# The opening loads of a macaron block: one issuing engine or two

## The chip, the cores and the metric

The kernel runs on all 8 cores of one Trainium2 chip. Each core works on its own data and no core waits for another. A core has a TensorE (matrix products), a VectorE, a ScalarE, a GpSimd and a SyncE (SP), each with its own instruction stream; they meet through semaphores. DMA engines, 16 to a core, move data between HBM and the on-chip memory; a load is issued by an engine's instruction stream and raises a semaphore by 16 when it has landed. The metric is the device time of the slowest core in microseconds (us). Lower is better.

## The reference

x has 4 batches of 1024 tokens with 128 features. The block is a macaron: a half-weighted FFN, an attention, a half-weighted FFN again, each on a layer norm of x.

```python
x = x + 0.5 * ffn(layernorm(x), Wc, bc, W1, b1, W2, b2)
x = x + attn(layernorm(x), gamma, w_q, w_kv, null_kv, q_scale, k_scale, w_out)
x = x + 0.5 * ffn(layernorm(x), Wc, bc, W1, b1, W2, b2)

# ffn: tokens in groups of 32; each of 32 experts x 4 sets takes one token of a group
logits = einsum('bntd,des->bntes', grouped, Wc) + bc + tie
perm = (logits == max(logits, axis=-3))
permuted = einsum('bntd,bntes->bnesd', grouped, perm)
inner = relu(einsum('bnesd,esdf->bnesf', permuted, W1) + b1)
result = einsum('bnesd,bntes->bntd', einsum('bnesf,esdf->bnesd', inner, W2) + b2, perm)

# attn: 16 heads of 64, cosine similarity x 8, two null keys, ALiBi, causal mask, softmax
```

All arithmetic is in fp32.

## The kernel before, in words

Two cores share a batch. A core takes every second group of 32 tokens as its own, and holds in `x` its 4 tiles of 128 own tokens and after them the 4 tiles of the other core (TILES = 8, OWN = 4). The first FFN (`f1_`) and the keys run over all 8 tiles, the queries and the second FFN (`f2_`) over the 4 own ones. `build` calls `ffn`, `attention` and `ffn` one after the other; each is a block in which every engine has one written order of work, and at whose end all engines meet.

`ffn` takes tokens in two parts of `tiles / 2`. VectorE waits for x (`take_tokens`, L1156), takes the statistics (L70, L74) and the reciprocal root (`rsqrt`), and makes z (L335, one instruction per tile). ScalarE first writes zeros into the two `taken` buffers (L298), then rounds each part of z to `zh` (L301) and copies its transpose from PSUM to `zT` (L303). TensorE first multiplies the identity with itself (`keep_clock`, L82), then transposes both parts of z (L201) and only then starts the logits (L208), for which it waits for the loads of Wc and bc (L205). VectorE adds bias and tie (L345) and finds the chosen token of each group (L349, L353); TensorE transposes that (L214), ScalarE and VectorE spread it into `taken` (L283), and TensorE gathers the tokens by products with the high and the low part of z (L223, L224), which both engines copy to `G` (L292). Then come 256 products with W1 (L248, `w1[:, NS * e + s, :]` against the tokens of one expert and set), for which TensorE waits once, for G and for W1, b1, W2 and b2 (L243). VectorE adds b1 (L371), ScalarE takes the relu (L316), and 64 products with W2 follow (L237), to which VectorE adds b2 (L364). Each result is put back to its token (L269, L322, L376, L258, L380).

The opening has a dictionary of functions that hook into the first FFN. `load` (L1088) is the whole program of SP there: x in one load, then Wc and bc, then nine small loads of the attention (gamma, q_scale and k_scale in two layouts, the null keys twice), then W1, b1, W2, b2, the distances to the null keys, w_out, the projections, the distance table and the transposed w_q, all issued by SP one after the other, without a wait between them. `vector_later` (L1141) waits for the nine small loads behind z, `gpsimd_later` (L1116) makes constants of the attention and waits for the distances to the null keys (L1127), and `scalar_later` (L1158) rounds the projections to their high part behind the relu (L1165).

Of the kernel before, what the change touches and what calls it, by code (L numbers as in the profile page):

```python
# [20 lines left out]
P = 128  # L21
# [63 lines left out]
def ffn(nc, x, tiles, ident, tie, weights, loaded, pre, opening=None):  # L85

    wc, bcol, w1, b1, w2, b2 = weights
# [20 lines left out]
    with ExitStack() as ctx:  # L108
# [64 lines left out]
        if opening:  # L173
            @block.sync
            def _(sp):
                opening["sync"](sp)
# [99 lines left out]
        def place(ops, eng, q, of, done):  # L276

            eng.wait_ge(perm_full, q + 1)
            chosen = ps[BANKS[q][0][2]]
            copy = {"act": nc.scalar.copy, "dve": nc.vector.tensor_copy}[ops]  # L280
            for g in of:
                rows = slice(GROUP * g, GROUP * g + GROUP)
                ins = copy(taken[q][rows, :, g, :], chosen[rows, 0:SIZE * P].rearrange("p (t e) -> p t e", t=SIZE))  # L283
            ins.then_inc(done, 1)

        def keep_tokens(ops, eng, q, of):

            copy = {"act": nc.scalar.copy, "dve": nc.vector.tensor_copy}[ops]
            for t in of:
                eng.wait_ge(g_full, SIZE * q + t + 1)  # L290
                n = (SIZE * q + t) * PER
                copy(G[:, :, n:n + PER], ps[BANKS[q][1][t]][:, :].rearrange("p (g e) -> p e g", g=PER)).then_inc(g_kept, 1)  # L292

        @block.scalar
        def _(act):
            act.wait_ge(zero_made, 1)
            for q in range(PARTS):
                nc.scalar.copy(taken[q][:, :, :, :].rearrange("p t g e -> p (t g) e"), zero[:, :].unsqueeze(1).to_broadcast([P, SIZE * PER, P])).then_inc(taken_zeroed, 1)  # L298
            for q in range(PARTS):
                act.wait_ge(z_ready, q + 1)  # L300
                nc.scalar.copy(zh[:, part(q), :], z[:, part(q), :]).then_inc(z_high, 1)  # L301
                act.wait_ge(zT_full, q + 1)
                nc.scalar.copy(zT[:, columns(q)], ps[BANKS[q][0][0]][:, 0:SIZE * P]).then_inc(zT_ready, 1)  # L303
            act.wait_ge(taken_zeroed, PARTS)
            for q in range(PARTS):
                place("act", act, q, range(PER // 2), taken_by_act)
            for q in range(PARTS):
                keep_tokens("act", act, q, range(0, SIZE, 2))
            act.wait_ge(hb_zeroed, 1)
            for j in range(INNER_STEPS):  # L310

                act.wait_ge(raw_ready, j + 1)
                mine = slice(INNER * j, INNER * j + INNER)
                for s in range(NS):
                    rows = slice(F * s, F * s + F)
                    ins = nc.scalar.activation(hb[rows, mine, s, :], raw[rows, mine, :], ACT.Relu)  # L316
                ins.then_inc(h_ready, 1)
            if opening:
                opening["scalar_later"](act)
            for i in range(0, tiles, 2):  # L320
                act.wait_ge(rt_full, i + 1)
                nc.scalar.copy(Rt[:, i, :, :], ps[i % 4][:, :].rearrange("p (g d) -> p g d", g=PER)).then_inc(rt_by[0], 1)  # L322
# [698 lines left out]
def build(nc, d, out):  # L1021
    N, DM = d["x"].shape
    TILES = N // P
    OWN = TILES // 2
    ES, NE = d["b2"].shape[1], d["b1"].shape[1]
    HP = d["w_out"].shape[1]
    HEADS, NULLS, DH = d["null_kv"].shape
    ROWS = HEADS * NULLS
    GROUP = NE
    with ExitStack() as ctx:  # L1030
        sb = lambda n, s, t=F32: ctx.enter_context(nc.sbuf_tensor(n, s, t))
        sem = lambda n: nc.alloc_semaphore(n)
        x = sb("x", [P, TILES, P])
# [3 lines left out]
        wc = sb("wc", [P, ES])  # L1037
        bcol = sb("bcol", [P, 1])
        w1 = sb("w1", [P, ES, P // (ES // NE)])
        b1 = sb("b1", [P, NE])  # L1040
        w2 = sb("w2", [P, NE, P])
        b2 = sb("b2", [P, ES])
        gcol = sb("gcol", [P, 1])
        qs = sb("qs", [P, DH])
        ks = sb("ks", [P, DH])
        qs_col = sb("qs_col", [P, 1])
        ks_col = sb("ks_col", [P, 1])
        nk = sb("nk", [ROWS, 2, DH])
# [4 lines left out]
        null_dist = sb("null_dist", [P, OWN, 2])  # L1053
# [14 lines left out]
        x_loaded = sem("x_loaded")  # L1068
        choice_loaded = sem("choice_loaded")
        experts_loaded = sem("experts_loaded")  # L1070
        small_loaded = sem("small_loaded")
        null_loaded = sem("null_loaded")
        attention_loaded = sem("attention_loaded")
        qkv_loaded = sem("qkv_loaded")
# [11 lines left out]
        slopes = [start * start ** i for i in range(HEADS)]  # L1086

        def load(sp):  # L1088
            sp.dma_start(x[:, :, :], d["x"].rearrange("(t p) d -> p t d", p=P)).then_inc(x_loaded, 16)
            for to, name in ((wc, "Wc"), (bcol, "bc")):  # L1090
                sp.dma_start(to[:], d[name]).then_inc(choice_loaded, 16)
            sp.dma_start(gcol[:, :], d["gamma"].unsqueeze(1)).then_inc(small_loaded, 16)
            sp.dma_start(qs[:, :], d["q_scale"].unsqueeze(0).to_broadcast([P, DH])).then_inc(small_loaded, 16)
            sp.dma_start(ks[:, :], d["k_scale"].unsqueeze(0).to_broadcast([P, DH])).then_inc(small_loaded, 16)
            for k in range(2):
                sp.dma_start(nk[:, k, :], d["null_kv"].rearrange("h c d -> (h c) d")).then_inc(small_loaded, 16)
                sp.dma_start(qs_col[DH * k:DH * k + DH, :], d["q_scale"].unsqueeze(1)).then_inc(small_loaded, 16)
                sp.dma_start(ks_col[DH * k:DH * k + DH, :], d["k_scale"].unsqueeze(1)).then_inc(small_loaded, 16)
            for to, name in ((w1, "W1"), (b1, "b1"), (w2, "W2"), (b2, "b2")):
                sp.dma_start(to[:], d[name]).then_inc(experts_loaded, 16)  # L1100
            sp.dma_start(null_dist[:, :, :], d["null_dist"]).then_inc(null_loaded, 16)
            sp.dma_start(wo[:, :, :], d["w_out"]).then_inc(attention_loaded, 16)
            sp.dma_start(w_all[:, :, :, :], d["w_qkv"]).then_inc(qkv_loaded, 16)
            sp.dma_start(dist[:, :], d["dist"]).then_inc(attention_loaded, 16)
            sp.dma_start(wqT[:, :, :], d["w_qT"]).then_inc(attention_loaded, 16)

            sp.wait_ge(attention_loaded, 3 * 16)

        def make_constants(pool):

            nc.gpsimd.iota(tie_i[:, :], [[0, 4 * P // GROUP], [1, GROUP]], base=0, channel_multiplier=0).then_inc(iota_done, 1)
            nc.gpsimd.memset(ident[:, :], 0.0).then_inc(ident_zero, 1)
            pool.wait_ge(ident_zero, 1)
            nc.gpsimd.affine_select(out=ident[:, :], in_=ident[:, :], compare_op=ALU.not_equal, fill=1.0, base=0, pattern=[[-1, P]], channel_multiplier=1).then_inc(ident_made, 1)  # L1114
# [38 lines left out]
        def take_tokens(dve):  # L1153
            dve.wait_ge(iota_done, 1)
            nc.vector.tensor_scalar(tie[:, :], tie_i[:, :], 1e-6 / (GROUP - 1), None, ALU.mult)
            dve.wait_ge(x_loaded, 16)  # L1156

        def split_high(act):  # L1158

# [5 lines left out]
            nc.scalar.copy(wh[:, :, :, :], w_all[:, :, :, :]).then_inc(qkv_high, 1)  # L1165

        opening = {
            "scalar_later": split_high,
            "sync": load,
            "gpsimd": make_constants,  # L1170
            "gpsimd_later": make_attention_constants,
            "tensor": lambda pe: pe.wait_ge(ident_made, 1),
            "vector": take_tokens,
            "vector_later": square_null_keys,
        }
# [77 lines left out]
```

## Time and profile before

| | us |
|---|---|
| median of 3 runs (lowest to highest) | 284.13 (284.04 to 284.23) |
| profiled execution | 283.86 |
| span of its slowest core (core 3) | 282.1 |
| span of its fastest core | 274.9 |
| around the span | 1.76 |

| engine, core 3 | busy us | share of the span |
|---|---|---|
| TensorE products | 241.8 | 86% |
| TensorE weight loads | 212.2 | 75% |
| VectorE | 197.3 | 70% |
| ScalarE | 160.9 | 57% |
| GpSimd | 103.5 | 37% |

The profile is one execution, times count from the first instruction of a core. A timeline row gives start, duration, engine, line, operation, what is written and read, and the number of instructions merged into the row; in brackets stands how long the engine was idle before it, and what released it. Where that is "issue", the engine waited for nothing that the profile shows. PEclk is the granted clock of TensorE as a share of its upper level.

### The profile page before, as it was taken

The page shows a single profiled execution, that of the slowest core. Times are in us where ns is not written, and L with a number is a line of the kernel's source. Part 1 is how long each engine was busy: PE and PEld are TensorE (multiplying, and loading weights), DVE is VectorE, ACT ScalarE, POOL GpSimd, SP SyncE. Part 2 cuts the span into 40 slices and gives each one's busy share as a digit, 9 for nine tenths or more (in the row PEclk, how much of TensorE's full clock was granted, in tenths as well). Part 3 has the DMA queues.
Part 4 walks back from the last instruction along what each step waited for, and adds up shares of the span by engine and source line. Part 5 has one row for each costly group of instructions (what it writes and reads, how often), then busy time and mean ns, then how long its engine had stood idle before and what let it go on. Part 6 is the DMA issues. An engine that isn't in the chain of part 4 may idle for free. (4 is left out here: it accounts for less than half of the span.)

```text
span 282.1 us, 7285 instructions; the slowest of 8 cores (274.9 to 282.1 us)
## 1 busy us (share of the span) xinstructions
PE 241.8 (86%) x2727; PEld 212.2 (75%) x2727; DVE 197.3 (70%) x540; ACT 160.9 (57%) x398; POOL 103.5 (37%) x267
## 2 busy tenths in 40 slices
PE   6487378978757999999999999999999978597794
PEld 6355378677745888988988989889889877386682
DVE  2758138478768868989899799798997781537253
ACT  7116292304262895958959959679588572223601
POOL 6141617311073644647537446365370000210000
PEclk9869859979975899999999999999999999569799
DMA  4799800000000000000000000000000000000001
GB/s 94 190 304 297 297 6 0 2 1 0 2 1 0 0 2 2 1 2 5 0 2 2 0 5 0 2 3 0 2 3 0 2 0 2 0 3 0 6 0 41
DMA packets 4100, 9.05 MB, mean 32 GB/s; under 512 B 1504, under 2 KB 3296, under 8 KB 3680
## 3 DMA queue, kind: packets, MB, share of 16 engines
q1 hardware_dynamic: 4064, 8.58, 10.3%
q8 instruction: 22, 0.36, 0.5%
q14 instruction: 14, 0.11, 0.1%
HBM read 8.31 MB, written 0.26 MB: 30 GB/s over the span
## 5 line engine op out<-in xcount | busy, mean ns | idle before, releaser
L830 ACT ACTIVATE a_prob<-a_prob,a_neg_max 128x1024 f32<-128x1024 f32 (+3 forms) x64 | 52.7, 826 | 28.1 <-DVE a_neg_max L923 28.1
L923 DVE CUSTOM_DVE_ANT_0 a_prob<-a_ring,dist,a_null_min 128x512 f32<-128x512 f32 (+1 forms) x64 | 44.6, 735 | 6.7 <-PE a_ring L706 6.7
L714 PE MATMUL a_ring<-ident,a_prob 128*128 128x128 f32 x320 | 41.1, 276 | 1.6 <-DVE a_probT L909 1.6
L714 PEld LDWEIGHTS a_ring<-ident,a_prob 128*128 128x128 f32 x320 | 35.7, 142 | 5.5 <-issue 3.2
L732 PEld LDWEIGHTS a_outT<-a_probT,a_v 128*64 128x64 f32 x640 | 34.8, 137 | 2.6 <-issue 2.6
L732 PE MATMUL a_outT<-a_probT,a_v 128*64 128x128 f32 x640 | 36.7, 274 | 0.0
L621 POOL TENSOR_TENSOR a_square<-a_vectors 128x512 f32<-128x512 f32 x22 | 22.9, 1040 | 28.9 <-ACT a_vectors L851 26.8
L823 ACT COPY a_probT<-a_ring 128x512 f32<-128x512 f32 (+1 forms) x56 | 26.3, 563 | 8.0 <-PE a_ring L714 8.0
L760 PE MATMUL a_ring<-wh,a_xh 128*128 128x256 f32 (+2 forms) x72 | 25.2, 349 | 1.0 <-DVE a_xl L1004 1.0
L909 DVE COPY a_probT<-a_ring 128x512 f32<-128x512 f32 (+1 forms) x40 | 21.7, 577 | 5.8 <-PE a_ring L714 5.8
L597 POOL TENSOR_TENSOR a_unit<-a_vectors,a_rnorm 128x512 f32<-128x512 f32 x22 | 22.4, 1044 | 8.4 <-DVEq L976 6.9
L702 PE MATMUL a_ring<-a_kh,a_qh 64*128 64x512 f32 (+1 forms) x96 | 21.2, 435 | 3.4 <-DVE a_kl L987 1.8
L82 PEld LDWEIGHTS f_ps<-ident 128*128 128x128 f32 x116 | 17.9, 245 | 6.0 <-issue 3.6
L762 PE MATMUL a_ring<-wh,a_xl 128*128 128x256 f32 (+2 forms) x72 | 22.0, 305 | 0.0
L761 PE MATMUL a_ring<-wl,a_xh 128*128 128x256 f32 (+2 forms) x72 | 21.9, 305 | 0.0
L923 DVE CUSTOM_DVE_ANT_0 a_prob<-a_ring,dist,a_half_min 128x512 f32<-128x512 f32 (+1 forms) x32 | 20.4, 675 | 1.1 <-PE a_ring L706 1.1
L942 DVE SCALAR_TENSOR_TENSOR x<-a_ring,a_rtotal,x 128x128 f32<-128x128 f32 x64 | 17.9, 343 | 4.5 <-PE a_ring L741 4.4
L82 PE MATMUL f_ps<-ident 128*128 128x128 f32 x116 | 18.1, 329 | 3.4 <-POOL ident L1114 2.3
L237 PE MATMUL f_ps<-f_hb,w 128*128 128x128 f32 x128 | 18.6, 318 | 0.0
L704 PE MATMUL a_ring<-a_kl,a_qh 64*128 64x512 f32 (+1 forms) x96 | 18.3, 375 | 0.0
L237 PEld LDWEIGHTS f_ps<-f_hb,w 128*128 128x128 f32 x128 | 18.2, 232 | 0.1
L706 PE MATMUL a_ring<-a_kh,a_ql 64*128 64x512 f32 (+1 forms) x96 | 18.2, 374 | 0.0
(171 smaller groups left out, 482.6 us busy)
## 6 DMA issues: line engine op xcount, KB each, us to landing
w<-in_W SPq DMA_DIRECT2D x2, 2048.0 KB, 13.2
w_all<-in_w_qkv SPq DMA_DIRECT2D x1, 1728.0 KB, 22.9
x<-in_x SPq DMA_DIRECT2D x1, 512.0 KB, 5.1
wo<-in_w_out SPq DMA_DIRECT2D x1, 512.0 KB, 18.7
dist<-in_dist SPq DMA_DIRECT2D x1, 512.0 KB, 22.4
wqT<-in_w_qT SPq DMA_DIRECT2D x1, 512.0 KB, 24.3
out_x<-x SPq DMA_DIRECT2D x1, 256.0 KB, 2.4
wc<-in_Wc SPq DMA_DIRECT2D x1, 64.0 KB, 4.1
```

Source lines behind the costliest of these rows:

```text
L82: nc.tensor.matmul(out, ident[:, :], ident[:, :], start=True, stop=True)
L237: ins = nc.tensor.matmul(r_bank(j)[:, P * k:P * k + P], w2[:, e, :], h, start=True, stop=True)
L597: ops.tensor_tensor(unit[:, g, :, :, :], vectors[:, g, :, :, :], rnorm[:, g, :, :].unsqueeze(3).to_broadcast([P, 4, 2, DH]), ALU.mult).the ...
L621: nc.gpsimd.tensor_tensor(square[:, g, :, :, :], part, part, ALU.mult).then_inc(squared[g], 1)
L714: ins = nc.tensor.transpose(bank[:, P * (j % 4):P * (j % 4) + P], prob[t][:, h, P * j:P * j + P], ident[:, :])
L732: ins = nc.tensor.matmul(outT[own[h], P * t:P * t + P], v[r][:, j, own[h]], probT[t][:, h, P * j:P * j + P], start=(j == 0), stop=(j == ke ...
L760: nc.tensor.matmul(out, xh[:, c], high, start=True, stop=False)
L761: nc.tensor.matmul(out, xh[:, c], low, start=False, stop=False)
L762: ins = nc.tensor.matmul(out, xl[:, c], high, start=False, stop=True)
L823: nc.scalar.copy(probT[t][:, h, c:e], bank[:, 0:e - c]).then_inc(freed[k], 1)
L830: nc.scalar.activation(p, p, ACT.Exp, bias=neg_max[a][:, t, h:h + 1], scale=-1.0, accum_out=row_sum[a][:, t, h:h + 1]).then_inc(exp_done[t ...
L923: nc.vector.tensor_tensor_reduce(out=prob[t][:, h, first:end], in0=bank[:, 0:end - first], in1=dist[:, N - wide(t) + first:N - wide(t) + e ...
```

## The change

`load` is split. SP keeps x, now in two loads of 4 tiles each, and the large weights W1, W2, the projections, w_out, the distance table and the transposed w_q, in this order. The 14 small loads (Wc, bc, the nine of the attention, b1, b2 and the distances to the null keys) move to a new function `load_small`, which ScalarE runs at the start of its program, ahead of the zeroing of `taken`. VectorE waits for both halves of x. Sizes, layouts and semaphores of all other loads stay.

```diff
--- before.py
+++ after.py
@@ -293,6 +293,8 @@
 
         @block.scalar
         def _(act):
+            if opening:
+                opening["scalar"](act)
             act.wait_ge(zero_made, 1)
             for q in range(PARTS):
                 nc.scalar.copy(taken[q][:, :, :, :].rearrange("p t g e -> p (t g) e"), zero[:, :].unsqueeze(1).to_broadcast([P, SIZE * PER, P])).then_inc(taken_zeroed, 1)
@@ -1086,25 +1088,31 @@
         slopes = [start * start ** i for i in range(HEADS)]
 
         def load(sp):
-            sp.dma_start(x[:, :, :], d["x"].rearrange("(t p) d -> p t d", p=P)).then_inc(x_loaded, 16)
-            for to, name in ((wc, "Wc"), (bcol, "bc")):
-                sp.dma_start(to[:], d[name]).then_inc(choice_loaded, 16)
-            sp.dma_start(gcol[:, :], d["gamma"].unsqueeze(1)).then_inc(small_loaded, 16)
-            sp.dma_start(qs[:, :], d["q_scale"].unsqueeze(0).to_broadcast([P, DH])).then_inc(small_loaded, 16)
-            sp.dma_start(ks[:, :], d["k_scale"].unsqueeze(0).to_broadcast([P, DH])).then_inc(small_loaded, 16)
-            for k in range(2):
-                sp.dma_start(nk[:, k, :], d["null_kv"].rearrange("h c d -> (h c) d")).then_inc(small_loaded, 16)
-                sp.dma_start(qs_col[DH * k:DH * k + DH, :], d["q_scale"].unsqueeze(1)).then_inc(small_loaded, 16)
-                sp.dma_start(ks_col[DH * k:DH * k + DH, :], d["k_scale"].unsqueeze(1)).then_inc(small_loaded, 16)
-            for to, name in ((w1, "W1"), (b1, "b1"), (w2, "W2"), (b2, "b2")):
+            for q in range(2):
+                half = slice(OWN * q, OWN * q + OWN)
+                sp.dma_start(x[:, half, :], d["x"].rearrange("(t p) d -> p t d", p=P)[:, half, :]).then_inc(x_loaded, 16)
+            for to, name in ((w1, "W1"), (w2, "W2")):
                 sp.dma_start(to[:], d[name]).then_inc(experts_loaded, 16)
-            sp.dma_start(null_dist[:, :, :], d["null_dist"]).then_inc(null_loaded, 16)
+            sp.dma_start(w_all[:, :, :, :], d["w_qkv"]).then_inc(qkv_loaded, 16)
             sp.dma_start(wo[:, :, :], d["w_out"]).then_inc(attention_loaded, 16)
-            sp.dma_start(w_all[:, :, :, :], d["w_qkv"]).then_inc(qkv_loaded, 16)
             sp.dma_start(dist[:, :], d["dist"]).then_inc(attention_loaded, 16)
             sp.dma_start(wqT[:, :, :], d["w_qT"]).then_inc(attention_loaded, 16)
 
             sp.wait_ge(attention_loaded, 3 * 16)
+
+        def load_small(act):
+            for to, name in ((wc, "Wc"), (bcol, "bc")):
+                nc.scalar.dma_start(to[:], d[name]).then_inc(choice_loaded, 16)
+            nc.scalar.dma_start(gcol[:, :], d["gamma"].unsqueeze(1)).then_inc(small_loaded, 16)
+            nc.scalar.dma_start(qs[:, :], d["q_scale"].unsqueeze(0).to_broadcast([P, DH])).then_inc(small_loaded, 16)
+            nc.scalar.dma_start(ks[:, :], d["k_scale"].unsqueeze(0).to_broadcast([P, DH])).then_inc(small_loaded, 16)
+            for k in range(2):
+                nc.scalar.dma_start(nk[:, k, :], d["null_kv"].rearrange("h c d -> (h c) d")).then_inc(small_loaded, 16)
+                nc.scalar.dma_start(qs_col[DH * k:DH * k + DH, :], d["q_scale"].unsqueeze(1)).then_inc(small_loaded, 16)
+                nc.scalar.dma_start(ks_col[DH * k:DH * k + DH, :], d["k_scale"].unsqueeze(1)).then_inc(small_loaded, 16)
+            for to, name in ((b1, "b1"), (b2, "b2")):
+                nc.scalar.dma_start(to[:], d[name]).then_inc(experts_loaded, 16)
+            nc.scalar.dma_start(null_dist[:, :, :], d["null_dist"]).then_inc(null_loaded, 16)
 
         def make_constants(pool):
 
@@ -1153,7 +1161,7 @@
         def take_tokens(dve):
             dve.wait_ge(iota_done, 1)
             nc.vector.tensor_scalar(tie[:, :], tie_i[:, :], 1e-6 / (GROUP - 1), None, ALU.mult)
-            dve.wait_ge(x_loaded, 16)
+            dve.wait_ge(x_loaded, 2 * 16)
 
         def split_high(act):
 
@@ -1165,6 +1173,7 @@
             nc.scalar.copy(wh[:, :, :, :], w_all[:, :, :, :]).then_inc(qkv_high, 1)
 
         opening = {
+            "scalar": load_small,
             "scalar_later": split_high,
             "sync": load,
             "gpsimd": make_constants,
```

## Rows read from the trace of the kernel before

**Rows 1.** Spans and mean granted clock of two of the eight cores.
```profile
core 3: 282.1 us, clock 0.915
core 7: 279.9 us, clock 0.917
```

**Rows 2.** Timeline of VectorE, the first work on x: core 3, then core 7.
```profile
5.98 1.64 DVE L70 BATCH_NORM_STATS2 f_bn<-x 128x6 f32<-128x128 f32 x8 [3.88 <-DMA x<-in_x]
4.58 1.65 DVE L70 BATCH_NORM_STATS2 f_bn<-x 128x6 f32<-128x128 f32 x8 [2.47 <-DMA x<-in_x]
```

**Rows 3.** Timeline of TensorE, core 3, from the logits to the attention's first transposes.
```profile
15.56 3.61 PE L208 MATMUL f_ps<-f_zT,wc 128*128 128x512 f32 x4
...
26.00 0.40 PE L223 MATMUL f_ps<-f_taken,f_zh 128*128 128x512 f32 x1
...
28.80 1.25 PE L248 MATMUL f_ps<-f_G,w 128*32 128x32 f32 x120 [0.78 <-DVE f_G L292]
34.12 1.94 PE L248 MATMUL f_ps<-f_G,w 128*32 128x32 f32 x128 [4.07 <-issue]
37.84 0.34 PE L248 MATMUL f_ps<-f_G,w 128*32 128x32 f32 x8 [1.79 <-issue]
38.11 9.69 PE L237 MATMUL f_ps<-f_hb,w 128*128 128x128 f32 x64
...
57.48 0.24 PE L788 MATMUL a_outT<-ident,nkn 64*128 64x64 f32 x1 [1.06 <-PEq L108]
```

**Rows 4.** DMA: one queue (packets, MB, share), one load (KB, us to landing).
```profile
q8 instruction: 22, 0.36, 0.5%
...
b<-in_b SPq DMA_DIRECT2D x1, 64.0 KB, 16.8
```

**Rows 5.** Timeline of TensorE, core 7, the same stretch.
```profile
22.54 0.40 PE L223 MATMUL f_ps<-f_taken,f_zh 128*128 128x512 f32 x1
...
31.65 1.93 PE L248 MATMUL f_ps<-f_G,w 128*32 128x32 f32 x128 [5.04 <-issue]
35.92 0.34 PE L248 MATMUL f_ps<-f_G,w 128*32 128x32 f32 x8 [2.34 <-issue]
36.19 8.71 PE L237 MATMUL f_ps<-f_hb,w 128*128 128x128 f32 x64
...
54.59 0.24 PE L788 MATMUL a_outT<-ident,nkn 64*128 64x64 f32 x1 [1.06 <-PEq L108]
```

**Rows 6.** Timeline of TensorE, core 3, the products with W1 in the second FFN.
```profile
260.39 2.06 PE L248 MATMUL f_ps<-f_G,w 128*32 128x32 f32 x215 [0.78 <-DVE f_G L292]
264.51 0.63 PE L248 MATMUL f_ps<-f_G,w 128*32 128x32 f32 x41 [2.05 <-issue]
```

**Rows 7.** Stretches of core 3: length, busy time by engine, PEclk, DMA share, GB/s.
```profile
5.50:9.00 3.50, 3.50 (x33) 3.46 (x32) 2.58 (x18) 0.29 (x1) 0.20 (x1) 1.00 0.14 23
9.00:34.50 25.50, 14.41 (x203) 10.03 (x205) 14.87 (x36) 8.72 (x16) 9.35 (x62) 0.83 0.97 296
```

**Rows 8.** Timeline of SP, core 3: issues of loads, start and duration.
```profile
0.81 0.43 SPq L1089 DMA_DIRECT2D x<-in_x  x1
1.29 0.57 SPq L1091 DMA_DIRECT2D wc<-in_Wc  x1
...
7.47 0.57 SPq L1100 DMA_DIRECT2D w<-in_W  x1
...
9.02 0.96 SPq L1100 DMA_DIRECT2D b<-in_b  x1
```

**Rows 9.** Timeline of ScalarE, core 3, its start and the first part.
```profile
0.80 1.28 ACT L298 ACT_TABLE_LOAD   x1 [0.80 <-PEq L1243]
2.10 3.70 ACT L298 CAST f_taken<-f_zero 128x2048 fp32r<-128x2048 f32 x2
12.55 0.62 ACT L301 CAST f_zh<-f_z 128x512 fp32r<-128x512 f32 x1 [6.76 <-DVE f_z L335]
13.72 0.59 ACT L303 COPY f_zT<-f_ps 128x512 f32<-128x512 f32 x1 [0.55 <-PE f_ps L201]
```

## The prediction, made before the change was run

> **What bounds the kernel now.** The time is that of the slowest core, so I read the spans first: core 3 ends at 282.1 us and core 7 at 279.9, at granted clocks of 0.915 and 0.917 [rows 1]. The profiled execution took 283.86 us, 1.76 more than the span of core 3; the median of the runs is 284.13, 0.27 above it. The change touches loads alone, and the last of those is used in the opening, so I follow core 3 through the first FFN by the timelines.
>
> VectorE starts when x has landed, at 5.98 us on core 3 and at 4.58 on core 7 [rows 2]. From there one chain runs: statistics, z, transposes, logits (TensorE from 15.56), permutation, grouped tokens G, and the products with W1 from 28.80 [rows 3]. These 256 products, 128x32 each, don't run through. TensorE does 120 in 1.25 us, stands 4.07 us, does 128, stands 1.79, does 8 [rows 3]. The releaser of both pauses is "issue": no semaphore held it. So neither W1 nor G is late there. The pauses are 128 products apart, that is 256 instructions with the weight loads. The queue called instruction moved 22 packets with 0.36 MB [rows 4], 16.4 KB each, or 64 bytes for each of 256 instructions. I read the pauses as waits for the next block of TensorE's own program.
>
> How long does such a block take? On core 3 the block that arrived at 34.12 could be asked for when TensorE entered the block before, 128 products earlier: 120 in W1 and eight before it, at 26.00 [rows 3]. That is 8.12 us. The next was asked for at 34.12 and came at 37.84: 3.72 us. On core 7 the same two took 31.65 - 22.54 = 9.11 and 35.92 - 31.65 = 4.27 us [rows 5]. In the second FFN, with no loads under way, the border is 87 products into the 215 (260.39 + 87/215 x 2.06 = 261.22) and the block came at 264.51: 3.29 us [rows 6]. The difference lies in the load: from 9.0 to 34.5 us the DMA engines were busy 97% at 296 GB/s, and from 5.5 to 9.0 only 14% [rows 7]. The first block was fetched under that load, the second as it ran out. So the load costs the opening (4.07 + 1.79) - 2.05 = 3.8 us, and its engines stood nearly idle for 3.5 us while SP issued eleven small loads between x and W1, from 1.29 to 7.47 [rows 8].
>
> The Trainium skill (Runtime: NRT & Kernel Launch, section Instruction fetch mechanics) says that blocks of 256 instructions are refilled by the sequencer's own DMA queue while the current block runs, and that crossing a border is mostly hidden. The trace agrees on the size and not on the hiding: 4.07 us stood open. By that page the pauses would be something else and the first rival below would hold.
>
> **The change part by part.** *SP.* x takes two issues in place of one, 0.48 us apart by the step from x to the next issue [rows 8]; W1 is third, at 0.81 + 2 x 0.48 = 1.77 in place of 7.47, then W2, the projections, w_out, dist, wqT. The queue is idle no more after x. x's data are through between 5.0 and 6.0 us (it landed at 5.98), the stream of 25.5 us then ends between 30.5 and 31.5; I take 30.8 in place of 34.5.
>
> *x itself.* VectorE now waits for both halves, so no half can bring a gain, and everything behind is late by what x is late. Now the small loads come beside x in a second queue, not behind it. They are most of the 14% of 3.5 us, 0.5 us of engine time [rows 7]; and the partner core's W1 comes earlier too. Bounds: 0, and the 1.40 us between cores 7 and 3 as what a competitor of x can cost [rows 2]. I take 0.4, near the 0.5.
>
> On two queues the Trainium skill (DMA: Bandwidth & Descriptors, section Queues, rings and completion order) says that each DMA engine takes turns between the queues with work, packet by packet. No run here has shown two data queues yet; by it x would pay the small loads' share, by the old order nothing.
>
> *ScalarE.* It issues 14 loads ahead of its table load (1.28) and the zeroing of the two takers (3.70) [rows 9]. SP's eleven took 7.47 - 1.29 = 6.18 us, 0.56 each; 14 make 7.9. ScalarE is then free at 0.81 + 7.9 + 1.28 + 3.70 = 13.7 in place of 5.80. It does zh (0.62) and zT (0.59) of the first half by 14.9; before, zT came at 14.31, but the logits began only at 15.56, as TensorE had the second half's transposes ahead of them [rows 3, 9]. The second zh is done by 15.5, before the second transposes are. So on core 3 the issue is hidden with 0.66 us to spare, and is late one for one from 0.61 us per issue. On core 7, whose x landed 1.40 earlier, the logits would want zT by about 15.56 - 1.40 = 14.16: 0.7 late. Bounds per issue: the 0.43 of x and the 0.96 of the last bias load, which stood behind W1 and W2 [rows 8]; I take 0.56, eleven rows against one.
>
> *What the small loads feed.* The choice weights go first and are wanted at 15.56. Nine small ones are issued by 7.0; VectorE waits for them behind z, and stands idle for logits right after, so a us there is hidden. b1 and b2 are issued by about 8. In the kernel before, the last of the expert loads landed at 9.02 + 16.8 = 25.8 [rows 4, 8], 3.0 ahead of W1's first product; now W2 lands earlier, as nothing but x and W1 is ahead of it. GpSimd's null bias starts earlier, beside VectorE's maximum; I take nothing for it. SP's last wait ends with the stream, long before the FFN does.
>
> *The sum on core 3.* The first block is asked for at 26.00 + 0.4 = 26.4. Until 30.8 it gets 4.4/8.12 = 54% of the way, the rest at the pace of the second FFN: 0.46 x 3.29 = 1.5, so 32.3 in place of 34.12. The pause falls from 4.07 to 32.3 - 30.45 = 1.9. The next comes 3.29 later, at 35.6 in place of 37.84: 2.2 us won. The products with W2 then took 9.69 on core 3 and 8.71 on core 7 [rows 3, 5]; with less standing before them TensorE may be at the upper of its two levels sooner: between 0 and 1.0, I take 0.5. The attention starts at 57.48 - 2.7 = 54.8. From there to the end core 3 took 282.1 - 57.48 = 224.6. Span 279.4, profiled time 281.2, median about 281.4. Core 7: asked for at 22.54 + 0.4 + 0.7 = 23.6, stream over at about 29.8 (x through earlier by 1 us): 6.2/9.11 = 68%, and 0.32 x 3.29 = 1.1 gives 30.9, then 34.2 in place of 35.92. The attention starts at 52.9, and with its 279.9 - 54.59 = 225.3 it ends at 278.2. So core 3 or its like decides. The rest depends on how the clock falls in the attention; were core 3 to get core 7's 225.3, it would be 0.7 more. I say **281.3**, its own range 279.8 to 282.8.
>
> **The rivals.**
> *The pauses stay.* If they aren't the load's doing, or the stream ends no earlier as the halves and two queues slow it, the block comes 8.12 after 26.4, at 34.5, and the next 3.29 to 3.72 later: 0 to 0.4 later than now, 284.1 to 284.5, no change. For it: ends of blocks are inferred, not seen. Against: three latencies that order themselves by load on both cores.
> *The pause goes whole.* If the fetch is held only by the great rows of the projections, which now pass earlier, the first block is there by 30.45. The second is asked for at 30.45 and comes at 33.74, 4.1 earlier, and W2 runs in 8.71: 5.1 in all, **279.0**.
> *ScalarE is late: slower.* If its issues cost 0.96 with the 0.04 between them, as the last bias load did beside the stream, 14 take 14.0. ScalarE is free at 19.8, zT at 21.0, the logits 5.4 late on every core. From 0.9 each it decides. The block after the first is asked for at 35.5, and the last eight products come at 38.8, on core 7 too, where they came at 35.92. With 57.48 - 37.84 - 0.5 = 19.1 to the attention (core 3) and 225.3 behind it: 38.8 + 19.1 + 225.3 + 1.76 + 0.27 = **285.3**. For it: that row, and a stream that now starts before ScalarE is done. Against: the other eleven.
>
> **How the numbers follow.** A run of this kernel tells 0.2% (0.57 us) from no change. Forecast 0.56, the pause gone whole 0.16, the pauses stay 0.13, ScalarE late 0.15. So faster 0.72, same 0.13, slower 0.15. The range takes in the second rival down to 278.8 and the first wholly, and the slower one in part: 278.8 to 284.8.
>
> **What would show it.** On the slowest core: the DMA engines busy from about 2 us on and idle from 31; VectorE's statistics at 6.0 to 7.0; ScalarE's zeroing ending near 13.7 and the logits starting within 0.5 us of x's own shift; the first pause in W1 under 2.5 us, the second near 2; the last eight products by 36. The forecast is wrong if the first pause stays near 4 with the stream over, if the issues on ScalarE take over 0.7 each, or if the attention on some core takes over 226 us.

## The result, and the profile after

The changed kernel took 296.43 us in the median of 4 runs (294.49 to 299.4), the kernel before 284.12 beside it: 1.0467 times as long, with an interval of 1.0401 to 1.0534. The forecast of 281.3 and its range of 278.8 to 284.8 are missed, on the other side of no change. The profiled execution took 294.49 us; its slowest core is core 4, with 292.8. In some executions the cores of one die run at a lower granted clock and the time is longer; ratios are of the other executions alone, and so are not the quotients of the medians, which take in all (the profile of one_queue is of the slower kind).

Where the 12 us lie is seen first from the opening's marks, means over the eight cores from their timelines. "Squares" is VectorE's first work on the small loads (`nsq`), "logits" the end of its last addition to them (`f_L`).

| us | x landed | squares | logits | W1 starts | W2 starts | attention starts | from there to the end |
|---|---|---|---|---|---|---|---|
| before | 5.35 | 13.89 | 18.39 | 27.46 | 36.74 | 56.06 | 221.93 |
| after | 8.09 | 32.52 | 34.61 | 45.69 | 50.31 | 68.01 | 222.10 |

The attention starts 11.95 us later, and what follows it takes as long as before. Logits are 16.22 late; the way to W1 takes 2.01 more; W1 with its pauses takes 4.66 less, and W2 with what follows it 1.62 less.

VectorE of core 4, after, to be compared with [rows 2] (start, duration, line, operation; in brackets the idle time before and its releaser):

```profile
7.35 1.64 DVE L70 BATCH_NORM_STATS2 f_bn<-x 128x6 f32<-128x128 f32 x8 [5.25 <-DMA x<-in_x]
...
12.77 2.14 DVE L337 TENSOR_SCALAR f_z<-x,f_mv,f_rstd 128x128 f32<-128x128 f32 x8
32.70 0.22 DVE L1152 TENSOR_TENSOR nsq<-nk 64x64 f32<-64x64 f32 x1 [17.78 <-DMA ks_col<-in_k_scale]
...
33.38 1.41 DVE L347 SCALAR_TENSOR_TENSOR f_L<-f_ps,bcol,tie 128x512 f32<-128x512 f32 x2
```

ScalarE of the same core, to be compared with [rows 9]; the first rows are the issues that SP made before [rows 8]:

```profile
0.81 0.44 ACTq L1105 DMA_DIRECT2D wc<-in_Wc  x1
1.28 0.53 ACTq L1105 DMA_DIRECT2D bcol<-in_bc  x1
1.84 0.52 ACTq L1106 DMA_DIRECT2D gcol<-in_gamma  x1
2.39 0.45 ACTq L1107 DMA_DIRECT2D qs<-in_q_scale  x1
...
9.72 0.66 ACTq L1115 DMA_DIRECT2D null_dist<-in_null_dist  x1
10.42 1.28 ACT L300 ACT_TABLE_LOAD   x1 [10.42 <-issue]
11.71 3.70 ACT L300 CAST f_taken<-f_zero 128x2048 fp32r<-128x2048 f32 x2
```

VectorE's third row there (`nsq`) holds the loss: the engine stood 17.78 us behind z, held by the last of the nine small loads. TensorE, in its timeline of the same core, had its logits done at 20.3 and, after 2.19 us of `keep_clock`, waited for VectorE's permutation:

```profile
16.56 3.75 PE L208 MATMUL f_ps<-f_zT,wc 128*128 128x512 f32 x4 [0.47 <-ACT f_zT L305]
...
36.63 1.97 PE L214 MATMUL f_ps<-ident,f_permT 128*128 128x128 f32 x8 [14.34 <-DVE f_permT L355]
...
42.91 0.63 PE L223 MATMUL f_ps<-f_taken,f_zh 128*128 128x512 f32 x1
...
45.03 0.39 PE L223 MATMUL f_ps<-f_taken,f_zh 128*128 128x512 f32 x1
...
46.44 2.38 PE L248 MATMUL f_ps<-f_G,w 128*32 128x32 f32 x248 [0.78 <-DVE f_G L292]
51.16 0.27 PE L248 MATMUL f_ps<-f_G,w 128*32 128x32 f32 x8 [2.35 <-issue]
51.36 9.00 PE L237 MATMUL f_ps<-f_hb,w 128*128 128x128 f32 x64
```

Against [rows 3] the first pause is gone: by proportion TensorE reached product 120 near 47.6, and it went on, so its block of program had come by then. The second stayed, with 2.35. The gathers took 0.63 each until 43.7, after the 14 us in which TensorE stood, and 0.39 afterwards; the windows say why (length, busy time by engine, PEclk, DMA share, GB/s):

```profile
36.00:43.70 7.70, 6.31 (x18) 5.05 (x19) 5.19 (x8) 3.48 (x6) 4.93 (x21) 0.50 0.01 2
43.70:46.00 2.30, 1.96 (x7) 1.23 (x5) 1.14 (x3) 1.17 (x2) 0.64 (x2) 0.83 0.00 0
```

At 0.50 the granted clock is the lower of the two levels, 1.2 GHz; that is most of the 2.79 us that core 4 lost on the way from its logits to W1 (8.86 us before, 11.65 after). The DMA part of core 4's page, to be compared with [rows 4] (queues: packets, MB, share; loads: KB each, us to landing):

```profile
DMA packets 4116, 9.05 MB, mean 31 GB/s; under 512 B 1520, under 2 KB 3312, under 8 KB 3696
q1 hardware_dynamic: 2448, 8.32, 8.8%
...
q10 hardware_dynamic: 1632, 0.25, 0.5%
...
w_all<-in_w_qkv SPq DMA_DIRECT2D x1, 1728.0 KB, 25.2
...
qs<-in_q_scale ACTq DMA_DIRECT2D x1, 32.0 KB, 21.3
ks<-in_k_scale ACTq DMA_DIRECT2D x1, 32.0 KB, 24.3
...
bcol<-in_bc ACTq DMA_DIRECT2D x1, 0.5 KB, 5.8
gcol<-in_gamma ACTq DMA_DIRECT2D x1, 0.5 KB, 13.6
b<-in_b ACTq DMA_DIRECT2D x1, 16.0 KB, 23.5
```

ScalarE's queue is q10: 1632 packets with 0.25 MB. Gamma is 512 bytes and took 13.6 us. Of the 4116 packets, 4116 - 3696 = 420 have 8 KB or more: one for each of the 128 rows of W1, W2 and the projections, and the 36 instruction fetches. By this count a row of W1, 16 KB, is one packet; at 296/16 = 18.5 GB/s [rows 7] it holds a DMA engine for 0.89 us. Each engine has 24 such rows (those of the projections are 13.5 KB), and 102 packets of q10: 88 of data and, as the count fits, one per load that raises the semaphore (q1's 2448/16 = 153 come out the same way, as 144 rows and 9 loads). If the engine takes one packet from each queue in turn, gamma's 8 + 1 packets pass beside 9 rows from x's landing on, 7.35 + 9 x 0.89 = 15.4; it landed at 1.84 + 13.6 = 15.4. The next, q_scale, is due 9 x 0.89 later, at 23.4; it landed at 2.39 + 21.3 = 23.7. One row per packet is about the most that it cost: over the eight cores gamma landed 6.3 to 8.3 us behind x, q_scale 5.9 to 8.3 behind gamma, and k_scale, with nine packets too, only 2.2 to 4.7 behind q_scale. The other 39 packets of the nine, k_scale's among them, get through only as the great rows end, 2.85 + 25.2 = 28.0, and the rest of the stream by 32.

### The profile page after: what moved, and what is told of

The parts are those of the page before. It is cut to its first block and busy times, and to the rows that moved or that the text cites. A ratio compares the mean times of both kernels' runs of the same rounds, so it can differ in the third digit from the quotient of the medians.

```text
span 292.8 us, 7286 instructions; the slowest of 8 cores (287.4 to 292.8 us)
## 1 busy us (share of the span) xinstructions
PE 242.7 (83%) x2727; PEld 214.4 (73%) x2727; DVE 195.8 (67%) x540; ACT 160.8 (55%) x398; POOL 104.3 (36%) x267
## 2 busy tenths in 40 slices
DMA packets 4116, 9.05 MB, mean 31 GB/s; under 512 B 1520, under 2 KB 3312, under 8 KB 3696
## 3 DMA queue, kind: packets, MB, share of 16 engines
q1 hardware_dynamic: 2448, 8.32, 8.8%
q10 hardware_dynamic: 1632, 0.25, 0.5%
## 5 line engine op out<-in xcount | busy, mean ns | idle before, releaser
L704 PE MATMUL a_ring<-a_kh,a_qh 64*128 64x512 f32 (+1 forms) x96 | 20.4, 419 | 3.5 <-DVE a_kl L989 1.9
L82 PEld LDWEIGHTS f_ps<-ident 128*128 128x128 f32 x116 | 18.5, 251 | 5.5 <-issue 3.1
L82 PE MATMUL f_ps<-ident 128*128 128x128 f32 x116 | 18.7, 336 | 3.4 <-POOL ident L1122 2.3
L773 PE MATMUL a_ring<-ident,a_unit 128*128 128x128 f32 x96 | 15.4, 286 | 3.3 <-DVE a_unit L599 3.3
L989 DVE SCALAR_TENSOR_TENSOR a_kl<-a_ring,key_scale,a_kh 128x512 fp32r<-128x512 f32 x16 | 12.0, 750 | 8.4 <-ACT a_kh L876 8.4
## 6 DMA issues: line engine op xcount, KB each, us to landing
w_all<-in_w_qkv SPq DMA_DIRECT2D x1, 1728.0 KB, 25.2
```

The costliest lines, as they stand in the source:

```text
L82: nc.tensor.matmul(out, ident[:, :], ident[:, :], start=True, stop=True)
```

## The experiments

The theory to be tested is that of turns: a small packet of the second queue waits for one great row of the first, whatever its own size. Ratios are to the kernel before on the same chip.

**pieces.** The great loads cut by columns, in rows of 2 KB (W1, W2 in 8 loads each) and 1.5 KB (projections in 9). Bytes and order stay.

```diff
+                n = to.shape[1] // 8
+                for c in range(8):
+                    mine = slice(n * c, n * c + n)
+                    sp.dma_start(to[:, mine, :], d[name][:, mine, :]).then_inc(experts_loaded, 16)
...
+            for c in range(HP + 1):
+                sp.dma_start(w_all[:, c, :, :], d["w_qkv"][:, c, :, :]).then_inc(qkv_loaded, 16)
```

> The changed kernel, with W1, W2 and the projections loaded in pieces: 8 loads of 2 KB per partition for each of W1 and W2 in place of one of 16 KB, 9 of 1.5 KB in place of one of 13.8 KB. Bytes, queues, order and waits stay. Theory 1 (the DMA engines take turns between the two queues packet by packet, so a packet of a small load waits for one row of a large one, 0.88 us for 16 KB at 18.5 GB/s per engine): a turn now costs 0.11 us, the nine small loads land by 12, VectorE's wait for them (17.8 us after z) falls under 1 us, the time comes to 284 to 288. Theory 2 (small loads are late because the engines are full, by bytes) and theory 3 (ScalarE's descriptors stand behind those of SP's large loads): they land at 30 or later, the time stays at 293 to 298.

Measured: 286.36 us, ratio 1.0091 (1.0049 to 1.0132). Core 4's VectorE, from its timeline:

```profile
17.53 0.22 DVE L1156 TENSOR_TENSOR nsq<-nk 64x64 f32<-64x64 f32 x1 [3.84 <-DMA ks_col<-in_k_scale]
```

On the mean of the cores the squares come at 18.30 in place of 32.52, with the same bytes in the same order: neither bytes nor order held them. The size of the other queue's packets fits, but this run alone doesn't show it, as SP's 25 issues also feed the stream more slowly: from 6 to 14 us core 4's engines moved 141, then 237 GB/s, where they had moved 355 and 309. The nine were expected by 12 and VectorE's wait under 1 us; both missed. Part of what is left of the loss is ScalarE's: its issues took 0.90 us each on the mean, and TensorE waited 2.00 to 7.81 us for `zT`. On core 4:

```profile
19.16 3.75 PE L208 MATMUL f_ps<-f_zT,wc 128*128 128x512 f32 x4 [4.30 <-ACT f_zT L305]
```

**rows_4k.** The same with 4 loads for each of W1 and W2 and 3 for the projections: rows of 4 to 4.6 KB.

> The changed kernel with the large rows in pieces of 4 to 4.6 KB (4 loads each for W1 and W2, 3 for the projections): between the changed kernel (16 KB rows, the nine small loads complete at 31.1 to 33.5 us) and pieces (2 KB rows, 16.3 to 21.6). Turn-taking by packet: a turn costs 4 KB / 18.5 GB/s = 0.22 us, some 48 turns, 10.6 us from about 5 to 8 us on: VectorE goes on at 17 to 23, the last small load's latency is 9 to 15 us, 284 to 289. A rival, that what helped in pieces was the slower issue of the large loads (25 issues in place of 3) and not the length of a row: near 2 KB's 16 to 21 or below only if SP's issues alone thin the stream, else as the changed kernel, 30 or later.

Measured: 284.78 us, ratio 1.0105 (0.9993 to 1.0217), which settles nothing by itself; the trace does:

```profile
20.29 0.22 DVE L1157 TENSOR_TENSOR nsq<-nk 64x64 f32<-64x64 f32 x1 [6.47 <-DMA ks_col<-in_k_scale]
```

Rows of 16, 4 and 2 KB put the squares at 32.52, 21.83 and 18.30 (means). A thinner stream is not all of it: from 14 to 22 us core 4's engines moved more here than in the kernel after (323 and 346 GB/s against 225 and 254), and yet the nine had landed by 20.3, where there it took until 32.7. Gamma to q_scale, nine packets, took 8.3, 4.6 and 3.2 us on core 4 (7.0, 3.3 and 2.1 on the means): less with shorter rows, but not in proportion. Turns alone would make it proportional; what else a turn costs stays open.

**sp_waits.** SP waits for Wc, bc and the nine before it issues W1; ScalarE still issues everything small.

```diff
+            sp.wait_ge(choice_loaded, 2 * 16)
+            sp.wait_ge(small_loaded, 9 * 16)
             for to, name in ((w1, "W1"), (w2, "W2")):
```

> The changed kernel, but SP waits for Wc, bc and the nine small loads before it issues W1. Two issuing engines, 14 issues on ScalarE and the halves of x stay; only the meeting of small and large loads goes. Theories 1 to 3: the nine land by 10, W1 is issued at about 10 in place of 7.47 in the kernel before, the stream ends near 37 and the pauses in W1 are as before or 1 us longer: 284 to 288. A rival, that issuing on ScalarE and the late zeroing are what costs: 290 or more.

Measured: 284.35 us, ratio 0.9993 (0.9956 to 1.003). VectorE, ScalarE and the loads (KB, us to landing) of core 4:

```profile
12.73 0.21 DVE L1154 TENSOR_TENSOR nsq<-nk 64x64 f32<-64x64 f32 x1
```
```profile
8.75 1.28 ACT L300 ACT_TABLE_LOAD   x1 [8.75 <-issue]
```
```profile
b<-in_b ACTq DMA_DIRECT2D x1, 64.0 KB, 4.0
...
ks_col<-in_k_scale ACTq DMA_DIRECT2D x2, 0.2 KB, 2.8
```

Without great rows beside them the same loads land in 2.5 to 4.4 us on core 4, and VectorE doesn't wait on any core. Issuing from ScalarE costs nothing that the time shows, (8.75 - 0.81)/14 = 0.57 us per issue; 12 us of loss need the second queue *and* the great rows. The first pause in W1 is 3.18 us on the mean; with a later stream it was expected at the 3.77 of before or up to 1 us longer.

**late_square.** Of the kernel after, VectorE's wait for the nine and its squares move behind the copies to `G`.

```diff
-            if opening:
-                opening["vector_later"](dve)
...
                 keep_tokens("dve", dve, q, range(1, SIZE, 2))
+            if opening:
+                opening["vector_later"](dve)
```

> The changed kernel, with VectorE's wait for the nine small loads (and its five instructions on them) moved from before the logits to behind the copies of G. The loads land as late as in the changed kernel. Theory 1 (and 2 and 3): the front runs through, G is ready near 31, but b1 and b2 land only at 32 and hold W1's products: they start at 32 to 33 in place of 44 to 47, with no first pause, as the program block has long arrived, and a second of 2 us; 283 to 288. A rival, that the front is late by x and ScalarE: over 290.

Measured: 287.78 us, ratio 1.0133 (1.0089 to 1.0177). TensorE of core 0:

```profile
34.02 1.83 PE L248 MATMUL f_ps<-f_G,w 128*32 128x32 f32 x120 [4.63 <-DMA b<-in_b]
37.29 1.94 PE L248 MATMUL f_ps<-f_G,w 128*32 128x32 f32 x128 [1.44 <-issue]
```

The wait for the nine was most of the loss, and what is late next is b1 and b2, which stand behind them in the queue: W1 was held by them for up to 4.63 us (0.78 is usual). The expectation that the first pause is gone missed on seven of eight cores, with 1.44 to 2.59 us. On core 0 the block came at 37.29. By the prediction's rule it was asked for eight products ahead of W1, at 27.35. That makes 9.9 us, although the engines were only 51% busy from 30 to 32 us and 9% after that.

**bias_first.** late_square, with b1 and b2 issued on ScalarE right behind Wc and bc.

```diff
+            for to, name in ((b1, "b1"), (b2, "b2")):
+                nc.scalar.dma_start(to[:], d[name]).then_inc(experts_loaded, 16)
             nc.scalar.dma_start(gcol[:, :], d["gamma"].unsqueeze(1)).then_inc(small_loaded, 16)
```

> The kernel after, with VectorE's wait for the nine small loads behind the copies of G (as in the run late_square) and b1 and b2 issued on ScalarE right behind Wc and bc, ahead of the nine. Theory (a small packet of ScalarE's queue passes only once for each 16 KB row of SP's queue, so the place in the queue sets the landing): b1 takes the place that gamma had, and gamma landed near 15.4 us; b2 is eight packets per engine behind it and lands at 22 to 23; the nine land from 27 us to the end of the stream near 32. W1 then starts when G is there, 30.5 to 32.5, with less than 1 us of hold (0.78 is the usual), where late_square showed holds of up to 4.63 by b. Attention from 58.0 on the mean, ratio 1.003 to 1.012. Rival (ScalarE's queue as a whole is starved until the stream of great rows thins out, whatever the order in it): b1 and b2 land at 27 to 33 as in late_square, the holds of 1 to 4.6 us on W1 stay, ratio near late_square's 1.013.

Measured: 284.38 us, ratio 1.0061 (1.0021 to 1.0101). The page of core 4 on the loads, and its TensorE:

```profile
b<-in_b ACTq DMA_DIRECT2D x1, 64.0 KB, 18.9
...
b<-in_b ACTq DMA_DIRECT2D x1, 16.0 KB, 14.2
gcol<-in_gamma ACTq DMA_DIRECT2D x1, 0.5 KB, 23.8
```
```profile
30.66 1.25 PE L248 MATMUL f_ps<-f_G,w 128*32 128x32 f32 x120 [0.78 <-DVE f_G L292]
32.98 1.34 PE L248 MATMUL f_ps<-f_G,w 128*32 128x32 f32 x128 [1.05 <-issue]
36.43 0.27 PE L248 MATMUL f_ps<-f_G,w 128*32 128x32 f32 x8 [2.12 <-issue]
```

b1 and gamma changed places: 14.2 us for 16 KB where gamma's 512 bytes had taken 13.6, and 23.8 for gamma. The place in the queue sets the landing, the size does not. W1 is held by nothing on any core. So this is the change without its fault, and it is still 0.6% slower: x lands at 8.02 (mean), W1 starts at 30.89, 3.43 later than before; the first pause is 1.55 in place of 3.77, 2.2 less, and the attention starts at 56.62 in place of 56.06. These 0.56 us are 0.2%; where the rest of the 0.6% lies is not shown.

**halves_alone.** The kernel before with x in two loads.

```diff
-            sp.dma_start(x[:, :, :], d["x"].rearrange("(t p) d -> p t d", p=P)).then_inc(x_loaded, 16)
+            for q in range(2):
+                half = slice(OWN * q, OWN * q + OWN)
+                sp.dma_start(x[:, half, :], d["x"].rearrange("(t p) d -> p t d", p=P)[:, half, :]).then_inc(x_loaded, 16)
```

> The kernel before with x in two loads of 4 tiles and VectorE waiting for both; nothing else. Forecast's view: the second half is issued 0.5 us later but the DMA engines are the limit, x is late by 0 to 0.4 and the time is within 0.2% of before. Rival (the halves themselves cost what x lost in the changed kernel, 1.3 to 4 us): x at 6.5 or later on every core, 285 or more.

Measured: 283.39 us, ratio 1.0016 (0.9964 to 1.0067); x at 5.39 on the mean, 5.35 before. The halves cost nothing that shows; x's delay in the kernel after comes from what is loaded beside it.

**shift_blocks.** The kernel before with 12 short products in TensorE's first `keep_clock`, which move the border of its program blocks within W1.

```diff
             keep_clock(nc, ident, ps[7][:, 0:P], 15 + tiles)
+            if opening:
+                for _ in range(12):
+                    nc.tensor.matmul(ps[7][:, 0:4], ident[:, :], ident[:, 0:4], start=True, stop=True)
```

> The kernel before with 12 short products (identity against 4 columns of itself) added behind the first keep_clock, in the 3.4 us that TensorE waits for z there. No load, wait or order changes; but all later TensorE instructions move back by 48 in its program. Theory of the pauses as waits for a program block of 256 instructions: the borders in W1 move from 120 and 248 products to about 96 and 224; the block that came 8.1 us after it was asked for is asked for some 6 us earlier, so the first pause falls to 0 to 1 us and the second grows, as its block is asked for at 30 under load, to 3 to 6: the last eight products come 0 to 2 us earlier, 282 to 284.2. Rival (the pauses hang on these products, on G or W1): pauses stay at 120 and 248 of 4 and 2 us.

Measured: 283.98 us, ratio 1.0052 (1.0003 to 1.01). TensorE of core 2:

```profile
28.39 2.15 PE L251 MATMUL f_ps<-f_G,w 128*32 128x32 f32 x224 [0.78 <-DVE f_G L295]
36.14 0.66 PE L251 MATMUL f_ps<-f_G,w 128*32 128x32 f32 x32 [5.61 <-issue]
```

The borders moved from products 120 and 248 to 96 and 224, as expected, with nothing changed in the data: the pauses are the program's. At 96 there is none now on any core; the one at 224 is 4.45 to 5.61. The attention starts 1.33 earlier on the mean, yet the time is not shorter; the rest took 222.85 against 221.93.

**one_queue.** All loads on SP as before, but W1, b1, W2, b2 ahead of the nine, and the squares behind the copies to `G`, as in late_square.

```diff
+            for to, name in ((w1, "W1"), (b1, "b1"), (w2, "W2"), (b2, "b2")):
+                sp.dma_start(to[:], d[name]).then_inc(experts_loaded, 16)
             sp.dma_start(gcol[:, :], d["gamma"].unsqueeze(1)).then_inc(small_loaded, 16)
```

> The kernel before, all loads on SP in one queue, x whole; W1, b1, W2, b2 moved ahead of the nine small loads, and VectorE's wait for those moved behind the copies of G. W1 is issued at 2.4 in place of 7.47. The fetch theory of the prediction (a block of TensorE's program takes 8 to 9 us while the loads run and 3.3 without): stream over near 31, first pause 1.5 to 2.5 in place of 4.07, second 2: 280 to 282.5. Rival (the pauses are not the load's doing): pauses of 4 and 2 remain, 283.5 to 284.5.

Measured: 283.21 us, ratio 0.9942 (0.9894 to 0.999). The first pause is 2.52 on the mean, W2 starts at 36.18. The median lies above the expected 280 to 282.5.

**queue_shift.** one_queue with the 12 products of shift_blocks.

> one_queue and shift_blocks together. If both act as the theories say: the first pause 0 to 1, the second 2 to 4 as the stream ends near 31; the attention starts 2 to 3 us earlier than in the kernel before: ratio 0.985 to 0.993. If the clock in the attention decides alone: 0.994 to 1.0 as one_queue.

Measured: 282.26 us, ratio 1.0008 (0.9967 to 1.005): the earliest attention of all, 53.45, and no gain that can be told; the rest took 224.69. The one pause is 4.57 on the mean, where 2 to 4 was expected.

**big_first.** All on SP: x, Wc, bc, then everything large, then the nine and the distances to the null keys; the squares behind the additions of b1.

```diff
+            for to, name in ((w1, "W1"), (b1, "b1"), (w2, "W2"), (b2, "b2")):
+                sp.dma_start(to[:], d[name]).then_inc(experts_loaded, 16)
+            sp.dma_start(w_all[:, :, :, :], d["w_qkv"]).then_inc(qkv_loaded, 16)
+            sp.dma_start(wo[:, :, :], d["w_out"]).then_inc(attention_loaded, 16)
...
             sp.dma_start(gcol[:, :], d["gamma"].unsqueeze(1)).then_inc(small_loaded, 16)
```

> The kernel before, all loads still on SP, x whole, then Wc, bc, W1, b1, W2, b2, the projections, w_out, the distance table, the transposed w_q, and only then the nine small loads and the distances to the null keys; VectorE's work on the nine stands behind the additions of b1. Theory (SP's queue was idle for 3.5 us in before, and the pauses in W1 are fetches of program blocks that the stream holds up): x lands as in one_queue, 5.4 to 5.9 on the mean; the stream runs full from 6 us and ends near 30 instead of 33 to 34.5; nothing waits for the small loads, which land by 33; the first pause falls from a mean of 3.77 to 1.8 to 2.6, W2 starts at 35.5 to 36.3 instead of 36.74 and the attention at 54.3 to 55.3 instead of 56.06. Ratio 0.992 to 0.997. Rival 1 (the gain of the opening is taken back by a lower clock in the attention, as in the run shift_blocks): the same opening, but the rest 223 to 226 instead of 221.9, ratio 0.998 to 1.003. Rival 2 (the pause doesn't depend on the stream): first pause 3.5 to 4.5, W2 36.7 to 37.2, ratio 1.000 to 1.003.

Measured: 282.20 us, ratio 0.9953 (0.991 to 0.9995). The windows of core 4:

```profile
6.00:26.00 20.00, 14.60 (x76) 11.10 (x76) 14.38 (x45) 5.80 (x10) 4.01 (x37) 0.91 0.97 319
26.00:30.00 4.00, 3.06 (x128) 2.27 (x127) 2.47 (x4) 1.28 (x4) 0.00 (x0) 1.00 0.86 285
30.00:34.00 4.00, 1.67 (x128) 1.53 (x128) 0.85 (x2) 3.00 (x8) 0.33 (x2) 0.80 0.14 22
```

The stream is full from 6 us and over by 30, as the prediction wanted it. The first pause is 2.03 on the mean, W2 starts at 35.52, the attention at 54.52 (1.54 earlier), the rest takes 222.63. This and one_queue are the two whose intervals lie below 1, by about half a per cent; their upper ends, 0.9995 and 0.999, nearly touch 1, and with ten runs compared, an interval that barely misses 1 can come by chance. They don't differ from each other by more than their intervals.

## Why the prediction was wrong, step by step

*What the small loads feed: the step that failed.* "Nine small ones are issued by 7.0; VectorE waits for them behind z, and stands idle for logits right after, so a us there is hidden." On core 4 the nine were issued by 8.5, near enough. But the step took the landing for granted, as if the 2.5 to 4.3 us in which the nine landed in the kernel before came with them; there they had the DMA engines to themselves, 14% busy [rows 7]. Beside the stream the last took 24.6 us, and VectorE stood 17.78. The same paragraph had b1 and b2 landing with the early stream; issued at 8.48, they landed at about 32, and held W1 as soon as the nine no longer did (late_square).

*Turns, priced from one side only.* The prediction weighed the Trainium skill (DMA: Bandwidth & Descriptors, section Queues, rings and completion order), by which an engine goes round its queues packet by packet, and asked only what x would pay for the small loads, in engine time: 0.5 us. The rule has a second side, what a small packet pays beside great ones, and there the price is up to one great row per packet. On core 4 the trace agrees with it, to 0.3 us for gamma and q_scale; later packets paid less (above), and with shorter rows the price didn't fall in proportion. The numbers stood in [rows 7] and in the 16 KB rows of W1: 0.89 us a turn, so the nine, some 57 packets per engine against 24 great rows, can't all be through before these rows are.

*x.* 0.4 was forecast between bounds of 0 and 1.40; the mean is 2.74, core 5 landed at 10.97. Halves: 0.04. ScalarE's queue without W1 (sp_waits): 1.07. W1 close behind x on one queue (big_first): 0.40. Both together more than their sum; with shorter rows less (7.70 with 4 KB, 6.80 with 2 KB). That x shares with the great rows then is argued, not shown.

*ScalarE.* Free at 10.42 + 1.28 + 3.70 = 15.4 on core 4, 1.7 after the forecast: 0.69 us per issue, 0.77 on the mean of the cores, in place of 0.56 and past its own sign of being wrong, 0.7. TensorE then waited for its `zT`, 0.47 us on core 4 and up to 1.73 on core 1. So the edge was nearer than "0.66 us to spare", and the rival of a late ScalarE had its mechanism, if not its size. Here it cost nothing, as VectorE was not there until 32.7; in bias_first, where it shows, logits follow x after 14.0 us in place of 13.0, and in pieces, with 0.90 per issue, the wait for `zT` came near the 5.4 us of that rival on some cores and passed it on core 7 (7.81).

*The pauses.* That they belong to the blocks of TensorE's program is shown by shift_blocks, which moves them. That the stream slows the blocks fits one_queue and big_first: the first block came at 32.02 and 31.57 on the means, 32.48 before, though W1 began 0.78 and 0.83 later. late_square doesn't fit the rule of when a block is asked for, so how long one takes stays open. The second pause stayed near 2.0 as forecast. The forecast's 2.2 us is also what the first pause lost in bias_first, but that is luck: on core 3 the block came at 34.19 there, where 32.3 was forecast and 34.12 was measured before, and the pause is shorter because W1 began later. In the kernel after W1 took 4.66 less, most of it the first pause, but only because it was 18 late.

*SP's stream.* W1 was issued at 1.84 and the engines of core 4 stood idle from 32, not from 30.8; nothing waited for that.

*What the opening is worth.* The prediction added core 3's own rest to an earlier start. That sum is too hopeful: in shift_blocks and queue_shift the attention began 1.3 and 2.6 us earlier and the time did not follow.

## What to carry to other kernels

A small load that is wanted soon must not run on a second queue beside loads with long rows: count its packets per DMA engine and price each by the row of the other queue (beside 16 KB rows 0.2 to 0.9 us each here), not by its own bytes. Put it ahead in the same queue, hold the great loads back until it has landed, or cut their rows; and ask of every moved load who waits for it next. One queue in order of need (one_queue, big_first) did better here than two engines issuing beside each other (bias_first); from sp_waits, which keeps the two streams apart, it can't be told.

## What the runs showed of the hardware

Some issues took far longer than others where many loads were queued: in big_first SP's issue of the null keys, 16 KB in all, took 4.97 us on core 7, and that of q_scale 3.27, where 0.43 to 0.6 is usual. That the full queue is the cause is inferred from the loads already waiting there. SP's timeline of core 7:

```profile
8.58 3.27 SPq L1099 DMA_DIRECT2D qs<-in_q_scale  x1
11.89 1.29 SPq L1100 DMA_DIRECT2D ks<-in_k_scale  x1
13.23 4.97 SPq L1102 DMA_DIRECT2D nk<-in_null_kv  x1
```

In one_queue the projections stood behind such issues and left the engines 62% busy from 18 to 22 us on core 3; in big_first nothing large did. From the attention's start to the end a core took 217.9 to 227.4 us over these runs, the longer ones mostly at the lower granted clocks (core 6 of bias_first 227.2 at 0.909, core 3 of big_first 218.6 at 0.956). The slowest of eight such draws is the time, so a gain of 1 to 2 us in the opening is easily lost; whether the earlier start itself lowers the clock was not tried.
